# Node stage of a four-layer graph network: the attribute product in high and low halves, the first residual and the second norm's output on ScalarE

**Profile.** The page is one execution under the profiler, slowest core; times in us unless marked ns, Lnnn a source line. Parts: engine busy times, 40 slices in busy tenths (PEclk is TensorE's granted clock), DMA queues, the critical chain, the costliest instruction groups (busy, mean ns, idle before and its releaser), DMA issues.

```text
span 6021.8 us, 92929 instructions
## 1 busy us (share of the span) xinstructions
PE 4429.3 (74%) x21349; PEld 3173.1 (53%) x21349; DVE 4165.1 (69%) x12399; ACT 2452.7 (41%) x5057; POOL 3804.2 (63%) x7599
## 2 busy tenths in 40 slices
PE   2332288887666679999999999999997888777300
PEld 2232277775655646666666666666664444656300
DVE  4550056665555579999999999999993444555477
ACT  0000067775111135555555555555552112544366
POOL 4624467777888867766666666666667775555544
PEclk6555599998677689999999999999998999999755
DMA  5736566665444433333232233223221222444587
GB/s 207 256 135 193 144 140 165 163 164 110 82 81 81 76 93 108 103 104 99 101 106 100 99 103 104 99 100 106 100 91 60 78 78 78 100 97 92 132 305 288
DMA packets 425847, 740.77 MB, mean 123 GB/s; under 512 B 107103, under 2 KB 215402, under 8 KB 400618
## 3 DMA queue, kind: packets, MB, share of 16 engines
q1 hardware_dynamic: 270698, 546.97, 27.0%
q0 software_dynamic: 140800, 101.79, 12.0%
q10 hardware_dynamic: 14208, 90.47, 3.9%
HBM read 418.18 MB, written 320.82 MB: 123 GB/s over the span
## 4 chain that ended last, share of the span: by engine, by line
POOL 19%; DVE 17%; PE 9%; issue 8%; DMA 8%; ACT 2%; POOLq 1%; DVEq 1%; SPq 0%; ACTq 0%
PE yB L1538 7%; DVE big L1155 6%; POOL x L705 4%; DMA x<-fd,uniq 4%; DVE stq L1122 3%; DVE vb L1165 3%; POOL fb L701 2%; POOL fa L701 2%; DMA fb<-x,dst_x 2%; DMA row<-x 2%; POOL py L805 1%; ACT big L1532 1%; POOL py L804 1%; POOL py L803 1%; DVE t L1137 1%
## 5 line engine op out<-in xcount | busy, mean ns | idle before, releaser
L705 POOL DMA_INDIRECT agg<-fd,uniq x400 | 643.4, 1608 | 230.3 <-issue 136.0
L1538 PE MATMUL yB<-big,w 128*128 128x512 f32 x1568 | 736.2, 592 | 0.0
L705 POOL DMA_INDIRECT attr<-ag,uniq x200 | 330.6, 1653 | 307.6 <-issue 202.2
L705 POOL DMA_INDIRECT x<-fd,uniq x200 | 314.9, 1574 | 270.8 <-DMA x<-fd,uniq 169.8
L1472 ACT CAST xh<-bk 128x512 fp32r<-128x512 f32 x196 | 114.7, 585 | 822.2 <-PE bk L1570 822.2
L1538 PE MATMUL bk<-fc,big 128*128 128x128 f32 x3200 | 388.5, 281 | 49.6 <-ACT fd L1515 44.3
L1538 PE MATMUL yA<-agT,w1a 96*128 96x512 f32 x784 | 418.9, 615 | 0.7 <-issue 0.7
L1538 PEld LDWEIGHTS yB<-big,w 128*128 128x128 f32 x1568 | 295.7, 189 | 222.5 <-issue 188.2
L1538 PEld LDWEIGHTS bk<-fc,big 128*128 128x128 f32 x3200 | 373.5, 195 | 68.8 <-issue 53.1
L1155 DVE TENSOR_TENSOR big<-big,att_b 128x512 f32<-128x512 f32 x392 | 408.2, 1082 | 0.3 <-ACT att_b L1480 0.3
L1538 PEld LDWEIGHTS bk<-w4s,prod 128*128 128x128 f32 x3136 | 381.3, 192 | 22.7 <-ACT prod L1486 5.3
(11 more groups left out here) (258 smaller groups left out, 12686.3 us busy)
## 6 DMA issues: line engine op xcount, KB each, us to landing
agg<-row ACTq DMA_DIRECT2D x49, 1024.0 KB, 6.5
agg<-row SPq DMA_DIRECT2D x49, 1024.0 KB
fa<-in_x_dram SPq DMA_DIRECT2D x196, 256.0 KB, 2.6
fb<-agg SPq DMA_DIRECT2D x196, 256.0 KB, 2.9
fc<-agg SPq DMA_DIRECT2D x196, 256.0 KB, 3.4
x<-fe SPq DMA_DIRECT2D x196, 256.0 KB, 2.0
out_dram<-big SPq DMA_DIRECT2D x49, 1024.0 KB, 4.8
va<-ends SPq DMA_DIRECT2D x150, 256.0 KB, 3.6
```

What stands on the lines that cost most here:

```text
L705: nc.gpsimd.indirect_dma_start(tab, bass.IndirectOffsetOnAxis(unique(tr.t, j, v), 0), tiles[j], None, compute_op=ALU.add).then_inc(done, 16)
L1538: return nc.tensor.matmul(o, l, r, start=(k == 0), stop=(k == n - 1))
```

**Timings so far.**

| what | value |
|---|---|
| time, median of 3 runs | 5996.48 us (5980.6 to 6000.73) |
| the profiled execution's own time | 6023.56 us |
| its span | 6021.8 us |
| busy over the span: TensorE, VectorE, ScalarE, GpSimd | 74%, 69%, 41%, 63% |
| busy in 200 us of the node stage (3000 to 3200) | TensorE 194.60, VectorE 191.94, ScalarE 106.86, GpSimd 126.56 us |
| granted TensorE clock there | 1.00 |

**Task.**

```python
x = _layernorm(x + _L0_gnn_ref(...))      # first norm:  x + relu(aggregate)
x = _layernorm(x + _L1_gnn_ref(...))      # second norm: its output is x2
# third layer, node by node:
agg = scatter_mean(edge_attr, row, n)     # 96 attributes per node
h = jnp.concatenate([x, agg], axis=1)
h = jax.nn.relu(h @ W1 + b1) @ W2 + b2    # W1: (128 + 96) x 256
attn = jax.nn.sigmoid(h @ Wa + ba)
h = h * attn
h = jnp.concatenate([x, h], axis=1)
return jax.nn.relu(h @ W3 + b3) @ W4 + b4
```

**Change tried.** The attribute part of the first layer is computed as three one-pass products of high and low halves (`w1ah`, `w1al`, `agT`, `agT_low`) instead of one f32 product, per half of the hidden units. VectorE makes the low half `agT_low` at the end of its step. ScalarE scales `va` for the first norm in four activations, and VectorE then adds `fc` in one operation in place of four. ScalarE also writes `x2s` in four activations in place of four of VectorE; GpSimd makes the bias for it together with the one that it already made.

```diff
-        agT = sb("agT", [A, 2, T])
+        agT = sb("agT", [A, 2, T], F32R)
+        agT_low = wcl[0:A, :, :].rearrange("a (s b) f -> a s (b f)", s=2)
...
-                steps.done(g.tensor_tensor(pnm[:], pa[:, 2, :], const(MINUS_HALF), ALU.mult))
+                steps.done(g.tensor_tensor(pnm[:], pa[:, 1:3, :], const(MINUS_HALF, 2), ALU.mult))
...
-                g.tensor_tensor(bias, pnm[:], y[:, 2, :], ALU.mult).then_inc(qn["scales"][idx.s], 1)
+                g.tensor_tensor(bias, pnm[:], y[:, 1:3, :], ALU.mult).then_inc(qn["scales"][idx.s], 1)
...
 VectorE, tile 2 of the step:
-                    before.now(dve, qn["scales"])
+                    tr.now(dve, qn["va_scaled"])
                     tr.again(dve, qn["x2"])
-                    for j in range(J):
-                        last = nc.vector.scalar_tensor_tensor(vb[:, tr.s, j, :], va[:, tr.s, j, :], nry[:, before.s, 0, j:j + 1],
-                                                              fc[:, tr.s, j, :], ALU.mult, ALU.add)
-                    last.then_inc(qn["v1"][tr.s], 1)
+                    nc.vector.tensor_tensor(vb[:, tr.s, :, :], va[:, tr.s, :, :], fc[:, tr.s, :, :], ALU.add).then_inc(qn["v1"][tr.s], 1)
...
 VectorE, tile 1:
-                    before.now(dve, qn["scales"])
-
-                    tr.again(dve, qn["x2T_ps"])
-                    tr.again(dve, qn["x2b"])
-                    for j in range(J):
-                        last = nc.vector.tensor_scalar(x2s[:, tr.s, j, :], vb[:, tr.s, j, :], nmean[:, before.s, 1, j:j + 1],
-                                                       nry[:, before.s, 1, j:j + 1], ALU.subtract, ALU.mult)
-                    last.then_inc(qn["x2"][tr.s], 1)
...
                     nc.vector.tensor_tensor(xl[:, tr.s, :], bk[0][:], xh[:, tr.s, :], ALU.subtract).then_inc(qn["x2T_low"][tr.s], 1)
+                    tr.now(dve, qn["agT"])
+                    tr.again(dve, qn["h1_ps"])
+                    nc.vector.tensor_tensor(agT_low[:, tr.s, :], bk[1][0:A, :], agT[:, tr.s, :], ALU.subtract).then_inc(qn["agT_low"][tr.s], 1)
...
 ScalarE, after zpart of tile 0:
+                tr = st.tile(2)
+                if tr:
+                    before.now(act, qn["scales"])
+                    for j in range(J):
+                        last = nc.scalar.activation(va[:, tr.s, j, :], va[:, tr.s, j, :], ACT.Copy, scale=nry[:, before.s, 0, j:j + 1])
+                    last.then_inc(qn["va_scaled"][tr.s], 1)
+                tr = st.tile(1)
+                if tr:
+                    before.now(act, qn["scales"])
+                    tr.again(act, qn["x2T_ps"])
+                    tr.again(act, qn["x2b"])
+                    for j in range(J):
+                        last = nc.scalar.activation(x2s[:, tr.s, j, :], vb[:, tr.s, j, :], ACT.Identity,
+                                                    bias=nbias[:, before.s, 0, j:j + 1], scale=nry[:, before.s, 1, j:j + 1])
+                    last.then_inc(qn["x2"][tr.s], 1)
...
 TensorE, first layer:
-                        mm(o, w1a[:, half], agT[:, tr.s, :], 0, 4)
-                        mm(o, w1h[:, half], xh[:, tr.s, :], 1, 4)
-                        mm(o, w1l[:, half], xh[:, tr.s, :], 2, 4)
+                        mm(o, w1ah[:, half], agT[:, tr.s, :], 0, 6)
+                        mm(o, w1al[:, half], agT[:, tr.s, :], 1, 6)
+                        mm(o, w1h[:, half], xh[:, tr.s, :], 2, 6)
+                        mm(o, w1l[:, half], xh[:, tr.s, :], 3, 6)
                         if k == 0:
                             tr.now(pe, qn["x2T_low"])
-                        last = mm(o, w1h[:, half], xl[:, tr.s, :], 3, 4)
+                        mm(o, w1h[:, half], xl[:, tr.s, :], 4, 6)
+                    tr.now(pe, qn["agT_low"])
+                    for k in range(2):
+                        last = mm(yA[:, k * T:(k + 1) * T], w1ah[:, k * P:(k + 1) * P], agT_low[:, tr.s, :], 5, 6)
                     last.then_inc(qn["h1_ps"][tr.s], 1)
```

More of the change, by code:

```diff
@@ L263, in gnn_kernel @@
         w1h, w1l = sb("w1h", [P, H], F32R), sb("w1l", [P, H], F32R)
+        w1ah, w1al = sb("w1ah", [A, H], F32R), sb("w1al", [A, H], F32R)
         w3xh, w3xl = sb("w3xh", [P, H], F32R), sb("w3xl", [P, H], F32R)
@@ L337, in gnn_kernel @@
         nry = sb("nry", [P, 2, 3, J])
-        nbias = sb("nbias", [P, 2, J])
+        nbias = sb("nbias", [P, 2, 2, J])
         pa, pb, pc, pd = (sb(n, [P, 3, J]) for n in ("pa", "pb", "pc", "pd"))
         pv, py2 = (sb(n, [P, 3, J]) for n in ("pv", "py2"))
-        pnm = sb("pnm", [P, J])
+        pnm = sb("pnm", [P, 2, J])
         kc = sb("kc", [P, 5])
@@ L479, in gnn_kernel @@
                    " stats scales",
-                   {"agT_ps": "other_ps", "x3_out": "rows_saved", "x2T_low": "turned_low", "zsum": "rows", "zpart": "turned_more", "scaled": "hot", "x2T_ps": "turned_ps", "x2T": "turned", "h1_ps": "hidden_ps", "h1": "hidden", "z_ps": "logit_ps",
+                   {"agT_ps": "other_ps", "x3_out": "rows_saved", "va_scaled": "sum", "agT_low": "sum_kept", "x2T_low": "turned_low", "zsum": "rows", "zpart": "turned_more", "scaled": "hot", "x2T_ps": "turned_ps", "x2T": "turned", "h1_ps": "hidden_ps", "h1": "hidden", "z_ps": "logit_ps",
                     "attn": "attention", "v0": "residual_0", "x2": "normed", "attr_in": "attr_loaded"})
@@ L1001, in _ @@
             dve.wait_ge(s_w, 16 * WEIGHTS)
-            parts = ((wcat, wch, wcl), (w1x, w1h, w1l), (w3x, w3xh, w3xl))
+            parts = ((wcat, wch, wcl), (w1x, w1h, w1l), (w3x, w3xh, w3xl), (w1a, w1ah, w1al))
             for k, (whole, high, low) in enumerate(parts):
@@ L1465, in node_scalar @@
                         last = nc.scalar.activation(fe[:, tr.s, j, :], t3[:, tr.s, j, :], ACT.Identity,
-                                                    bias=nbias[:, before.s, j:j + 1], scale=nry[:, before.s, 2, j:j + 1])
+                                                    bias=nbias[:, before.s, 1, j:j + 1], scale=nry[:, before.s, 2, j:j + 1])
                     last.then_inc(qn["x3"][tr.s], 1)
@@ L1624, in _ @@
                 attr_totals(tr)
-            pe.wait_ge(s_split, 6)
+            pe.wait_ge(s_split, 8)
             q0["rows"].all(pe)
@@ L1746, in node_tensor @@
                     tr.before(pe, qn["agT"])
+                    tr.before(pe, qn["agT_low"])
                     turned(bk[1], ag, tr.s, qn["agT_ps"][tr.s], A)
```

**Effect.** The kernel now needs 2.1% more time.

The changed kernel takes 6122.55 us (median of 4 runs, 6115.66 to 6125.69) against 5998.60 us before (5980.6 to 6003.11): a ratio of 1.0211, 95% interval 1.0188 to 1.0234, or 124 us slower. Its profiled execution took 6115.66 us.

The account below looks back on a forecast made before the run. The prediction took a ring of waits through VectorE, TensorE and ScalarE to set the node-stage tile. The low half added 196 x 0.62 = 121 us, less contention gave back some 5 us: 6112 us, between 6050 and 6175.

Parts of the forecast that it names:

- What sets the period is a ring.: Node stage, 196 tiles of about 12.19 us: waits passing from VectorE to TensorE, ScalarE and back to VectorE set the tile.
- A little less contention may give back some 5 us.: VectorE against GpSimd's bias sum in the node stage: slightly less contention, some 5 us off the total.
- The low half: 0.62 us, 121 us in all: Attributes' second low half, between the first low half and t3: holds VectorE about 0.62 us a tile, 196 x 0.62 = 121 us.
- What it takes from VectorE lies outside the ring.: Residual products and four normalising ones, 0.34 us each, removed after the gating multiply, under TensorE's third layer, outside the ring.
- What it takes from TensorE only lengthens its wait.: First layer: removing the four-pass attribute product only lengthens TensorE's wait for the gating multiply; no size given.
- ScalarE's late residual.: Eight more ScalarE activations, some 3.3 us a tile; VectorE waits some 0.6 us for the scaled residual, in spare time.
- The rival, that VectorE's load sets the period (5820 us).: Node stage: ring slack, VectorE's total load sets the period; 0.9 x 196 = 176 us saved, about 5820 us; chance of faster 0.10.

Follow-up runs that it names:

- first trace of the kernel before: Unchanged kernel before, the trace from which the prediction was made; node stage 2373.8 us, 11.91 us a tile at first and 12.26 us later.
- typical trace: Second trace of the unchanged kernel before, no edit: 5997.12 us in one run, one tile time of 11.91 us, stage 2318.9 us.

**Why the prediction's total was right and its account of the kernel before was not.**

**The cause of the 124 us.** The tile of the changed kernel is set by a ring of waits: VectorE from the t3 sum to the gating multiply, TensorE's third layer and transposes, ScalarE's high half, VectorE's low half, and t3 again. The new low half of the attributes stands in this ring and adds 0.59 us a tile: the tile less its pair of gating multiplies is 10.55 to 10.56 us in three kernels with it and 9.97 in the first trace of the kernel before. And the gating multiply now meets GpSimd's bias sum (the second norm's output plus `b4`), which adds 2.08 - 1.29 = 0.79 us more. Against that, the ring before with undisturbed gating multiplies (9.97 + 1.29 = 11.26 us) was 0.65 us shorter than the tile of the kernel's typical trace (11.91 us). So 11.91 - 0.65 + 0.59 + 0.79 = 12.64 us, where 12.63 were measured; the first trace gives the 9.97, two other kernels with the low half the 0.59, so the sum is not quite independent of what it explains. The 0.72 us are 141 us over 196 tiles; the stage grew by 137.8 us between the traces and the time by 124.

That the low half at its place is needed for the slowdown is shown from two sides: with the f32 product put back and ScalarE's new work kept, the kernel took 5953.5 us, 41 us faster than before; with the low half made at another place in VectorE's step, the work of all engines being the same (TensorE reading the low half of the tile before), it took 5961.1 us, 161 us less than the changed kernel. In both the gating multiply is undisturbed again. The contention by itself was tested with a bias sum cut to a quarter in the changed kernel: the pair became 0.55 us shorter, the tile 0.54 us, and the time 99 us. The halves alone, with VectorE's part as before, cost 69 us; the rest of the 124 comes only with both parts.

**The total.** Predicted were 6112 us, between 6050 and 6175, with a chance of 0.84 for slower; measured were 6122.55. The terms did not come out as the sum had them, though, and that the total did is in part luck.

**"What sets the period is a ring."** This was read from one trace of the kernel before, in which it held: tile 12.26 us, VectorE and TensorE both waiting for the engine ahead. A second trace of the same kernel, at 5997.12 us near the median of 19 others (6000.05), had a tile of 11.91 us, and in it VectorE waited 0.2 us in 84 tiles; its own work set the time, part of that being the second residual slowed from 1.13 to 2.16 us by the bias sum. TensorE was busy 199.63 of 200 us there and did not wait either, but with the bias sum cut to a quarter, which relieves VectorE alone, the tile fell to 11.68 us. This is the step that failed: the prediction took the tile as the ring's, with nothing to spare. In the typical trace the ring had 0.65 us to spare, so the low half alone would not have lengthened the tile at all (11.85 against 11.91, by this estimate); with the prediction's own mechanism and nothing else the change would have cost nothing.

**"A little less contention may give back some 5 us."** Mis-sized, and against the typical trace of the wrong sign. A pair of gating multiplies takes 1.28 us in that trace, 1.29 where it is undisturbed with ScalarE's new work, and 2.08 in the changed kernel: 0.79 x 196 = 155 us more of contention in the ring. Against the first trace (2.29 us) it is 0.21 us less, or 41 us given back. The two errors nearly cancel: +0.79 for the contention, -0.65 for the slack that was not seen.

**The low half: 0.62 us, 121 us in all.** Held as a cost in the ring: 0.59 us from the tiles less their gating pairs, 0.60 from its start to that of t3 in the timeline.

**"What it takes from VectorE lies outside the ring."** Held. VectorE's busy time in 200 us fell from 191.94 to 170.44 us, and the kernel became slower. The Trainium skill's page Perfetto Trace Analysis, section Identifying the Most-Contended Engine, takes the engine with the highest occupancy as the one to optimise first, and judges TensorE by other measures than its matmul busy time, the busy share of its weight loads among them. With VectorE at 96% of the stretch and weight loads at 61% (122.56 of 200 us) that points at this very change. The runs agree as far as the relief goes, as ScalarE's part alone gained 41 us; where the added work may stand is read from the waits.

**"What it takes from TensorE only lengthens its wait."** Held: TensorE's wait for the gating multiply rose from 0.34 to 1.04 us a tile. The first layer's products went from 3.19 us (3504.64 to 3507.83) to 2.90 (3500.59 to 3503.49), and none of the 0.29 us shortened the tile.

**ScalarE's late residual.** The prediction had VectorE wait 0.6 us for it without harm; measured 51.6 us in 80 tiles, 0.65 us. In the changed kernel VectorE waits again behind it in the same step, 0.59 us for TensorE's third layer and 0.38 for ScalarE's copy, so the time would be lost there anyway. And two faster kernels have more of it: 2.2 us with the f32 product put back, where TensorE never waits for VectorE, and 1.7 us with the low half moved, where TensorE's waits add up to 0.1 us a tile. ScalarE's eight activations cost (101.1 + 130.1) / 80 = 2.9 us a tile, not 3.3: the scaling copy takes 388 ns where the one with a bias takes 481.

**The rival, that VectorE's load sets the period (5820 us).** Its premise holds for the typical trace, its size does not: with the load taken off and no low half, the kernel took 5953.5 us, because TensorE, busy 200.00 of 200 us and without a wait, holds the tile at 11.68.

**Why the bias sum moved.** Both sides moved. From the start of the statistics of `vb` to the gating multiply it was 8.52 us in the second trace of before (3499.72 to 3508.24) and is 9.25 in the changed kernel (3507.81 to 3517.06): the four normalising products are gone from that stretch, but the low half and VectorE's waits for TensorE and ScalarE now lie in it. From the same start to the bias sum it was 9.21 us (to 3508.93) and is 8.74 (to 3516.55), as some of GpSimd's short operations on the way take less. So the bias sum started 0.69 us behind the gating multiply's start and now starts 0.51 us ahead of it; 0.73 us of this are the gating multiply's and 0.47 GpSimd's.

**What stays open.** The two parts of the change are not additive: alone they are +69 and -41 us, together +124. With the low half in place the ring and not VectorE's load sets the tile, so ScalarE's part has nothing to give. That the halves with it are slower than alone lies in the gating pair (1.74 us alone, 2.08 with both): on average the bias sum starts 0.68 us ahead of the gating multiply with the halves alone and 0.36 us with both, so less of it lies over the multiply. This is read from the two traces; no run moved one against the other alone. What puts an execution of the kernel before into the 12.26 us pattern is known up to the one meeting of two operations in which the first trace switched, and not beyond. Three of 19 further runs took 6048 to 6064 us, which would fit most of a stage in that pattern, but none of them was traced. Of the traces, the stage grew by 137.8 us (2318.9 to 2456.7) and the spans by 118.6; the stretch ahead of the stage was 20.0 us shorter (2184.1 to 2164.1), but it differs by 26.3 us between the two traces of the same kernel before, so this isn't the change's.

**What to carry to other kernels.**

When two engines look 96% busy, neither share says which sets the time: follow the waits round until they close into a ring, and place new work by whether it lies in that ring, not by which engine has room. An operation added inside the ring costs its full length once the ring sets the tile, and less by the ring's room where something else does; the same operation a few instructions later in the same engine's order was free here. Add to the sum what lies over the ring's operations on an engine that slows them, as GpSimd's sum does here, since a shift of about a microsecond moved that collision into the ring, and take a second trace of a kernel whose trace shows two tile times before its waits are trusted.

**What the runs showed of the hardware.**

- Two VectorE multiplies with both inputs in SBUF take 1.28 us undisturbed and 1.62 to 2.36 us under a GpSimd sum of 128x512, by how much of them it covers; that sum itself takes 1.28 us where it started ahead of them and 1.73 where it started behind (0.06 to 0.09 us behind the gating multiply, or 0.69 us); single ones went from 0.67 to 1.77 us. The Trainium skill's page SBUF — State Buffer, section Who interferes with whom, says that a VectorE instruction with two SBUF inputs contends with a GpSimd instruction that reads SBUF; the traces agree, with these numbers, and so do the four parts of the second residual (1.13 to 2.16 us).
- One kernel, with the same inputs, ran its node stage at 11.91 us a tile in one execution and mostly at 12.26 us in another, a difference of 54.9 us in the stage (2318.9 against 2373.8), at a granted clock of 1.00 in both. The execution with 12.26 us had 11.91 at first and changed over within a tile, when the bias sum came 0.06 instead of 0.69 us after the start of the gating multiply, and stayed there.
- At the granted clock of 1.00, three one-pass products of 96x512 in halves save 0.29 us for two outputs over the one f32 product: 2.90 us for 3.19 us of the whole first layer.
